# Row statistics computed inside the two mixtures, one exponential per mixture, and low parts of the first window length made on GpSimd

### What is the reference?

```python
x = x + _L0_gnn_ref(_layernorm(x))   # graph attention
x = x + _L0_ffn_ref(_layernorm(x))   # own layernorm, 8 experts of width 256, top 2, gelu
x = x + _L1_gnn_ref(_layernorm(x))   # two graph convolutions, then LSTMs over windows of 1, 2, 3, 4 nodes
x = x + _L1_ffn_ref(_layernorm(x))   # 8 experts of width 512, top 2, relu

# inside _L1_gnn_ref: the states of one window length feed the next
for p in range(1, MAX_SKIP + 1):
    last = _lstm_last(Wih[p - 1], Whh[p - 1], ..., h[:, :nw * p, :].reshape(Bv * nw, p, Hd))
    h = h.at[:, idx, :].set(last.reshape(Bv, nw, Hd))

# inside both mixtures
topk_scores, topk_idx = jax.lax.top_k(gate_scores, K)      # K = 2 of 8
topk_probs = jax.nn.softmax(topk_scores, axis=-1)
```

### Which lines change?

The bn_stats leave the stage that adds the features and the norm1 and norm3 stages go; both mixtures compute them in three batches (chunk 0; chunks 1 to 3; chunks 4 to 7). Chunk 1 is normalised after chunk 0 is placed, and the first prefix sum comes ahead of chunk 1 on TensorE. The softmax weights of all tokens are computed once, with one exponential. In the LSTM's first length GpSimd subtracts to make the low parts.

```diff
 # stage_graph_conv
-        with taking_statistics(c, "gc"):
-            add_features(c, f)
-            stage_row_stats(c, "norm3", False)
+        add_features(c, f)
 # add_features, VectorE
-                if wanted(1):
-                    dve.wait_ge(s["x_out"], done(g - 1))
-                    group_stats(dve, c, g - 1)
 # stage_lstm, GpSimd
+            for n in range(SHARES[2]):
+                split_share(2, n)
+            for i in range(3 * B // 2):
+                for t in plan[1, i][0]:
+                    z, n = q[t.par], width(t)
+                    pool.wait_ge(z["hi_ready"], t.splits + 1)
+                    pool.tensor_tensor(goal(h[1], t), as_goal(state[t.par][:, 0:n], t), goal(h[0], t).bitcast(F32), ALU.subtract).then_inc(z["lo_ready"], 1)
-            for p in range(2, MAX_WINDOW + 1):
+            for p in range(3, MAX_WINDOW + 1):
 # stage_lstm, VectorE, emit
+                if t.p <= 2 and t.splits:
+                    dve.wait_ge(z["lo_ready"], t.splits)
                 dve.tensor_tensor(state[par][:, 0:n], gate[GATE_O][par][:, 0:n], tc[par][:, 0:n], ALU.mult).then_inc(z["state_ready"], 1)
...
-                dve.wait_ge(z["hi_ready"], t.splits + 1)
-                dve.tensor_tensor(lo, made, hi.bitcast(F32), ALU.subtract).then_inc(z["lo_ready"], 1)
+                if t.p > 1:
+                    dve.wait_ge(z["hi_ready"], t.splits + 1)
+                    dve.tensor_tensor(lo, made, hi.bitcast(F32), ALU.subtract).then_inc(z["lo_ready"], 1)
 # stage_mixture
+    STATISTICS = [(0, 1), (1, 4), (4, CHUNKS)]
+    ROUNDS = 2 if affine else 1
 # TensorE
-                if n:
+                if n == 0:
+                    prefix(0)
+                elif n > 1:
                     prefix(n - 1)
 # ScalarE
-            act.activation(warm[:, :], c.ones[:, 0:1], ACT.Exp)
+            act.activation(warm[:, :], c.ones[:, 0:1], ACT.Sqrt)
+            def deviations(i):
+                begins, ending = STATISTICS[i]
+                cols = slice(begins * CT, ending * CT)
+                for n in range(ROUNDS):
+                    act.wait_ge(s["spread"], i * ROUNDS + n + 1)
+                    act.activation(sd[:, cols], v2[:, cols], ACT.Sqrt).then_inc(s["deviation"], 1)
             for n in range(CHUNKS + 1):
+                for i, (begins, _) in enumerate(STATISTICS):
+                    if begins == n:
+                        deviations(i)
...
-                if n:
-                    act.wait_ge(s["gap_ready"], n)
-                    act.activation(ex[:, :], gap[:, :], ACT.Exp).then_inc(s["exp_done"], 1)
                 if n in (1, 3):
                     split_hi(n - 1)
                     split_hi(n)
+            act.wait_ge(s["gap_ready"], CHUNKS)
+            act.activation(ex[:, :], gap[:, :], ACT.Exp).then_inc(s["exp_done"], 1)
 # VectorE
+            def statistics(i):
+                begins, ending = STATISTICS[i]
+                cols = slice(begins * CT, ending * CT)
+                if not affine:
+                    for t in range(begins * CT, ending * CT):
+                        last = tile_stats(dve, c, t)
+                    step(last)
...
+                root(dve.tensor_scalar(v2[:, cols], var[:, cols], EPS, None, ALU.add))
+                step(dve.reciprocal(c.rstd[:, cols], sd[:, cols]))
+            def begin_chunk(n):
+                for i, (begins, _) in enumerate(STATISTICS):
+                    if begins == n:
+                        statistics(i)
+                for g in range(n * PER, (n + 1) * PER):
+                    normalise(g)
+            begin_chunk(0)
             for n in range(CHUNKS):
-                if n + 1 < CHUNKS:
-                    for g in range((n + 1) * PER, (n + 2) * PER):
-                        normalise(g)
+                if 0 < n < CHUNKS - 1:
+                    begin_chunk(n + 1)
                 choose(n)
                 position(n)
-                weigh(n)
+                if n == 0:
+                    begin_chunk(1)
...
+            weigh()
 # build
         with taking_statistics(c, "att"):
             stage_attention(c)
-            stage_row_stats(c, "norm1", True)
-        recycle_semaphores(nc)
-        with taking_statistics(c, "mixture0"):
+            recycle_semaphores(nc)
             stage_mixture(c, c.scratch[0])
```

More of the change, by code:

```diff
@@ L817, in body @@
                     dve.tensor_tensor(xt, ps[:, par, :], xt, ALU.add).then_inc(s["x_out"], 1)
-                if wanted(1):
-                    dve.wait_ge(s["x_out"], done(g - 1))
-                    group_stats(dve, c, g - 1)
-            rounds(dve, c.GROUPS, 1, body)
+            rounds(dve, c.GROUPS, 0, body)
         @block.tensor
@@ L1170, in stage_mixture @@
         both, upto, place = (sb(n, [P, E, CT]) for n in ("both", "upto", "place"))
-        top1, top2, at1, at2, gap, ex, den = (sb(n, [P, CT]) for n in ("top1", "top2", "at1", "at2", "gap", "ex", "den"))
+        top1, top2, at1, at2 = (sb(n, [P, CT]) for n in ("top1", "top2", "at1", "at2"))
+        gap, ex, den = (sb(n, [P, TILES]) for n in ("gap", "ex", "den"))
+        mean2, half, sq, m2, var, sd, v2 = (sb(n, [P, TILES]) for n in ("mean2", "half", "sq", "m2", "var", "sd", "v2"))
         offset = sb("offset", [P, E])
@@ L1204, in stage_mixture @@
         H_BANK, SCORE_BANK, COUNT_BANK = 0, 2, 4
-        s = semaphores(nc, ctx, L, "numbered constants bias_zero bias_copied xn_ready transposed hT_ready routed step gap_ready exp_done row_sums offsets placed "
+        s = semaphores(nc, ctx, L, "numbered constants bias_zero bias_copied deviation spread xn_ready transposed hT_ready routed step gap_ready exp_done weighed row_sums offsets placed "
                        "listed split_hi split_lo biases_out turned x_hi_ready x_lo_ready up u_ready uhi_ready ulo_ready down y_ready y_turned goal_ready to_ready back_ready raw_in0 raw_in1 table_out0 table_out1 "
@@ L1208, in stage_mixture @@
                        + " first_in second_in both_in out_ready " + " ".join(f"made_in{i}" for i in range(NM)))
-        s.update({n: nc.alloc_semaphore(f"{L}_{n}") for n in [f"went{i}" for i in range(len(PARTS))] + [f"sent{i}" for i in range(NY)]
-                  + [f"stored{i}" for i in range(NT)]})
+        s = {**s, **{n: nc.alloc_semaphore(f"{L}_{n}") for n in [f"went{i}" for i in range(len(PARTS))] + [f"sent{i}" for i in range(NY)]
+                     + [f"stored{i}" for i in range(0 if affine else NT)]}}
         block = ctx.enter_context(nc.Block())
@@ L1548, in _ @@
             act.wait_ge(s["ulo_ready"], SLOTS * HC)
+            act.wait_ge(s["weighed"], 1)
             all_sent_back(act)
@@ L1566, in over, with root @@
                 return a.unsqueeze(2).broadcast_to(shape)
+            spreads = [0]
+            def statistics(i):
[5 more added lines that the diff above has]
+                    step(last)
+                me, mo, qe, qo = (c.halves[:, cols, j] for j in (1, 4, 2, 5))
+                def root(instruction):
+                    instruction.then_inc(s["spread"], 1)
+                    spreads[0] += 1
+                    dve.wait_ge(s["deviation"], spreads[0])
+                dve.tensor_tensor(mean2[:, cols], me, mo, ALU.add)
+                dve.tensor_tensor(half[:, cols], me, mo, ALU.subtract)
+                step(dve.tensor_tensor(m2[:, cols], qe, qo, ALU.add))
+                dve.tensor_scalar(c.mean[:, cols], mean2[:, cols], 0.5, None, ALU.mult)
+                step(dve.scalar_tensor_tensor(sq[:, cols], half[:, cols], 0.25, half[:, cols], ALU.mult, ALU.mult))
+                step(dve.scalar_tensor_tensor(var[:, cols], m2[:, cols], 1.0 / P, sq[:, cols], ALU.mult, ALU.add))
+                root(dve.tensor_scalar(v2[:, cols], var[:, cols], EPS, None, ALU.add))
+                step(dve.reciprocal(c.rstd[:, cols], sd[:, cols]))
+                if ROUNDS == 2:
+                    step(dve.tensor_tensor(sq[:, cols], var[:, cols], c.rstd[:, cols], ALU.mult))
+                    step(dve.tensor_tensor(m2[:, cols], sq[:, cols], c.rstd[:, cols], ALU.mult))
+                    root(dve.tensor_scalar(v2[:, cols], m2[:, cols], EPS, None, ALU.add))
+                    step(dve.reciprocal(half[:, cols], sd[:, cols]))
+                    step(dve.tensor_tensor(c.rstd[:, cols], c.rstd[:, cols], half[:, cols], ALU.mult))
             def normalise(g):
@@ L1590, in choose @@
                 pick(rest, top2, at2, second)
-                dve.tensor_tensor(gap[:, :], top2[:, :], top1[:, :], ALU.subtract).then_inc(s["gap_ready"], 1)
+                dve.tensor_tensor(gap[:, tiles], top2[:, :], top1[:, :], ALU.subtract).then_inc(s["gap_ready"], 1)
                 step(dve.tensor_tensor(both[:, :, :].rearrange("p e t -> p t e"), first[:, :, :], second[:, :, :], ALU.add))
@@ L1594, in choose, with weigh @@
                                        both[:, :, :].rearrange("p e t -> p (e t)"), 0.0, ALU.mult, ALU.add).then_inc(s["row_sums"], 1)
-            def weigh(n):
```

(23 more changed lines are left out.)

### What did one profiled run look like?

How to read it: one execution, slowest core, us unless ns; L and a number is a source line. 1 busy time by engine, 2 the same in 40 slices (tenths; PEclk the granted TensorE clock), 3 DMA queues, 4 the chain that set the end, 5 groups by cost and what they waited for, 6 DMA issues and landing times. The chain is left out here.

```text
span 1783.4 us, 24920 instructions
## 1 busy us (share of the span) xinstructions
PE 1292.7 (72%) x7424; PEld 1133.2 (64%) x7424; DVE 1137.1 (64%) x3007; ACT 897.9 (50%) x1519; POOL 835.5 (47%) x826
## 2 busy tenths in 40 slices
PE   2599995446656740379989769989955249999967
PEld 2499995334545530368878659888944237888847
DVE  6878884665646636643322497788776567777744
ACT  1388892115646633332222476666721117777746
POOL 1888881777777775100000010122004777777761
PEclk9899996557989985699999899999965559999988
DMA  5499600444656636011010499700003656888837
GB/s 193 106 271 269 141 1 25 124 129 150 194 158 186 190 100 202 30 36 35 24 48 24 121 270 270 173 1 1 1 19 123 210 182 201 260 258 259 251 119 273
DMA packets 243796, 250.96 MB, mean 141 GB/s; under 512 B 18400, under 2 KB 213728, under 8 KB 238048
## 3 DMA queue, kind: packets, MB, share of 16 engines
q1 hardware_dynamic: 224224, 207.59, 42.5%
q0 software_dynamic: 19456, 41.98, 6.6%
HBM read 125.18 MB, written 124.34 MB: 140 GB/s over the span
## 5 line engine op out<-in xcount | busy, mean ns | idle before, releaser
L987 POOL CAST ls_w_hi<-ls_raw 128x256 fp32r<-128x256 f32 (+1 forms) x10 | 6.1, 607 | 404.5 <-DMA ls_raw<-in_WhhT 285.4
L1340 POOL DMA_INDIRECT rows_out<-L1ex_back,L1ex_to x156 | 155.4, 996 | 54.5 <-issue 46.8
L1340 POOL DMA_INDIRECT rows_out<-L0ex_back,L0ex_to x156 | 156.8, 1005 | 47.6 <-issue 46.7
L404 POOL TENSOR_TENSOR att_e<-att_e,att_q 128x1024 f32<-128x1024 f32 x64 | 150.5, 2373 | 31.2 <-ACT att_e L462 31.2
L1333 POOL DMA_INDIRECT rows_in<-L1ex_made,L1ex_pos x128 | 130.1, 1016 | 57.1 <-issue 38.7
L1333 POOL DMA_INDIRECT rows_in<-L0ex_made,L0ex_pos x128 | 126.0, 984 | 58.1 <-issue 38.7
L1512 ACT ACTIVATE L1ex_u<-L1ex_ps,L1ex_wt 128x512 f32<-128x512 f32 x156 | 107.5, 689 | 58.4 <-PE L1ex_ps L1416 51.1
L1416 PE MATMUL L1ex_ps<-L1ex_x_hi,L1ex_wt 128*128 128x512 f32 x312 | 130.5, 419 | 5.1 <-DVE L1ex_x_lo L1671 3.7
L1087 PE MATMUL ls_ps<-gc_y_hi,ls_w_hi 128*128 128x344 f32 (+2 forms) x334 | 111.9, 335 | 28.8 <-ACT ls_go L1020 18.2
L1679 DVE TENSOR_TENSOR L1ex_u_lo<-L1ex_u,L1ex_u_hi 128x512 fp32r<-128x512 f32 x156 | 108.4, 695 | 36.1 <-ACT L1ex_u_hi L1514 30.8
L512 PE MATMUL att_ps<-att_Wh,att_pT 128*128 128x129 f32 x1024 | 126.2, 276 | 2.7 <-ACT att_pT L481 2.7
(11 more groups left out here) (343 smaller groups left out, 3968.9 us busy)
## 6 DMA issues: line engine op xcount, KB each, us to landing
rows_in<-unused_row SPq DMA_DIRECT2D x16, 4224.0 KB, 36.8
L1ex_wt<-split_weights SPq DMA_DIRECT2D x39, 1028.0 KB, 7.2
L0ex_wt<-split_weights SPq DMA_DIRECT2D x39, 516.0 KB
L0ex_rows<-rows_in SPq DMA_DIRECT2D x39, 264.0 KB, 2.9
L1ex_rows<-rows_in SPq DMA_DIRECT2D x39, 264.0 KB, 3.5
L0ex_made<-rows_out SPq DMA_DIRECT2D x16, 512.0 KB, 7.8
gc_adj<-in_adjT SPq DMA_DIRECT2D x16, 512.0 KB, 3.6
split_weights<-L1ex_wt SPq DMA_DIRECT2D x8, 1024.0 KB, 7.7
```

What stands on the lines that cost most here:

```text
L404: pool.tensor_tensor(e[i % NE][:, :], e[i % NE][:, :], q[i % NQ][:, :], ALU.add).then_inc(s["e_ready"], 1)
L987: pool.tensor_copy(w_hi[w][:, cols], raw[w][:, cols]).then_inc(s["next_hi"], 1)
L1340: pool.indirect_dma_start(d.made[:, :], bass.IndirectOffsetOnAxis(to[j % NY][:, k:k + 1], 0), back[:, j % NY, k * P:(k + 1) * P], None).th ...
```

### How long did it take before?

| | us |
|---|---|
| median of 3 runs | 1785.12 |
| the profiled execution's own time | 1785.1 |
| its span in the profile | 1783.4 |
| TensorE busy | 1292.7 (72%) |
| VectorE busy | 1137.1 (64%) |
| ScalarE busy | 897.9 (50%) |
| GpSimd busy | 835.5 (47%) |

### What was predicted before the run?

It took VectorE as nearly full in the LSTM's first length, GpSimd's first scatter as pacing the first mixture and TensorE's slots as setting the end: -6.5 - 2 + 5 is -3.5 us, giving 1781.5 us, range 1772 to 1789.

### Faster or slower?

The edit hardly moved the run time (-0.25%).

| | before | after |
|---|---|---|
| median of 16 runs, us | 1785.03 | 1780.39 |
| ratio | | 0.9975 (95%: 0.9968 to 0.9982) |
| the profiled execution's own time | 1785.1 | 1782.01 |
| its span | 1783.4 | 1780.3 |
| GpSimd busy | 835.5 | 868.3 |

The change saves 4.5 us (0.25%). What lies between the stretches is 1.1 us shorter after, in stages that the change leaves nearly as they were. So this one pair of profiles cannot say where the gain lies; the experiments can.

The account below looks back on a forecast made before the run.

Parts of the forecast that it names:

- a gain that was put 4 us too high: LSTM's first length: low parts leaving VectorE give back about 6.5 us over 12 pairs.
- a loss that was put over 4 us too high: Second mixture: TensorE starts on the slots about 5 us later than before, entered as +5 us.
- Low parts: LSTM's first length: without two low parts of 0.79 us a pair on VectorE, 12 pairs save about 6.5 us.
- the pace of a pair of items: LSTM's first length: a pair falls from 4.57 to 4.0 us; ScalarE's activations alone would set about 3.6 us.
- First mixture: It follows GpSimd's first scatter, about 4 us earlier; starving at chunk 1 eats half, so 2 us saved.
- the forecast starving at the second chunk of tokens: First mixture: GpSimd starving at chunk 1 eats half of the about 4 us by which its first scatter comes earlier.
- Second mixture: Its earlier start is given back in routing; TensorE starts on the slots about 5 us later and sets the end.
- the second batch of statistics: Second mixture's routing: batch two, 24 tiles in small steps and a trip to ScalarE, costs 7 us on the path.
- the third batch's square root: Second mixture: it stands behind ScalarE's weight splits that wait for DMA, ahead of the third chunk's choosing; no separate size.
- The first scatter: Second mixture: GpSimd's first scatter, before at 1355.5 us, comes 9 us earlier.
- the mixture's first work on VectorE: Second mixture: starts some 10 us earlier, with TensorE's transposes holding the adding at about 0.9 us a group.
- the first normalised tile: Second mixture: its first batch costs about 4 us, so this tile comes 6 us earlier.

### Why was the prediction right, and where it was not?

**The outcome.** The forecast was 1781.5 us in a range of 1772 to 1789; 1780.39 us was measured, 4.5 us (0.25%) below the kernel before. The direction and the total were right, but the total by luck: a gain that was put 4 us too high and a loss that was put over 4 us too high cancelled.

**The main cause** is two savings: the low parts of the LSTM's first window length leave VectorE, the fullest engine there, and the first mixture's routing starts without waiting for a statistics stage of its own. Each part of the change was undone or done alone; each price is a difference of ratios to the kernel before:

- low parts of the first window length on GpSimd: 2.5 us saved (undone, the kernel took 1782.49 us, ratio 0.9989 against 0.9975);
- the first mixture's statistics inside it: 2.5 us saved (undone: 1784.05 us, ratio 0.9989);
- one exponential for all tokens: about 1.6 us saved (alone on the kernel before: 1783.53 us, 0.9991, with an interval that includes no gain);
- the second mixture's statistics inside it: about 2.3 us lost (undone: 1778.66 us, ratio 0.9962, with an interval that overlaps the changed kernel's).

Together 4.3 us of the 4.5 measured. The first two are known to about 2 us each, an estimate from the widths of the intervals, so by the times alone they are barely told from nothing, but the profiles agree with both: the LSTM stage is 2.5 us and the first mixture 2.7 us shorter by the means. The last two are not told from nothing, and together they come to less than 1 us. The part that looked largest, bn_stats and a stage out of the way before the second mixture, shows no gain in the times.

**Low parts: wrong in size (6.5 us forecast, 2 to 2.5 measured).** The step that failed is the pace of a pair of items (the first length's work comes in 12 pairs), which the sum took as 4.0 us: it was 4.40 to 4.48, against 4.52 to 4.57 before. The profile before had shown that two cell products take 1.63 us instead of 0.93 beside GpSimd, and that slowing was counted too low. After, one of the pair's two casts goes from 0.47 to 1.25 us and the products from 0.93 to 1.85, so 1.7 us of delay stands against 1.6 us of subtractions removed. When GpSimd did one column only of each low part, with the same waits, casts and products fell back, the pair took 3.4 us and the kernel 1768.20 us: the sharing costs 12 us here. That the stage still gains over 2 us is read from the profiles only: from the first input gate to the first forget gate, which comes at the start of the second window length, it took about 65.0 us with the low parts on VectorE and 61.5 with them on GpSimd. The pairs, 0.12 to 0.15 us shorter each, give 1.4 to 1.8 of this. Most of the rest is the last pair: before, GpSimd's weight splits for the later lengths lay over it and it took 6.1 us, and now they come behind it. The Trainium skill, SBUF — State Buffer, section "SBUF: two separate sides", calls the pair of ports that the two engines share a lock: whichever instruction starts first holds it to its end, and the other waits. The trace agrees in the main: a state product that starts 0.17 us ahead of a subtraction keeps its 0.51 us, and the cast that starts 0.38 us behind it ends 0.33 us after it. As a whole cast takes 0.47 us, some 0.14 us of the cast's time did overlap. By the runs the move was still worth 2 us, against 14 (12.2 more) if the two had not met.

**First mixture: right (2 us forecast, 2.5 measured).** The forecast was that this mixture follows GpSimd's first scatter (routing places the tokens in 8 chunks, GpSimd scatters their rows, and then 39 slots of rows go through the experts), which would come about 4 us earlier, and that half would be lost again. This holds: the scatter came at 305.9 us instead of 310.2, and half of that was kept. But what eats the other half is less the forecast starving at the second chunk of tokens (0.7 us) than a wait for the first slot's result, 5.3 us in the profile after and 2.0 to 5.2 in three others, because the last chunk was placed 6.7 us later. It had not been seen that TensorE's start could bind here too; when ScalarE's square roots were put ahead of its weight splits, that wait vanished, and from attention's end to GpSimd's last scatter back it took 395.4 us instead of 396.3 to 398.1.

**Second mixture: the mechanism right, the size wrong (TensorE's start on the slots 5 us later forecast; the last placed chunk, which lets it start, 0.3 us later measured, counted from the first added feature group).** Everything named is in the trace: the second batch of statistics costs 6.6 us on the path (1340.3 to 1346.8), the second chunk no longer overlaps the first, and the third batch's square root waits behind the weight splits. The last chunk is placed after 153.5 us instead of 153.2, so the head start is given back, but no more. The steps that failed are two terms. The first scatter came 11.7 us earlier counted so (35.9 us behind the first added group instead of 47.6), where 9 was forecast: the mixture's first work on VectorE began 12.1 us earlier where some 10 were taken, and its first batch cost 3.2 us instead of 4, so the first normalised tile came 8.9 us earlier and not 6. And 12.0 us of lead were lost on the way to the last chunk, where the sum took 14 (from 9 earlier to 5 later). Both errors went the same way, 2.7 and 2 us. The root's place alone is worth 3 us in this mixture: put ahead of the splits, in both mixtures, the kernel took 1774.76 us, 5.6 less.

**What the prediction did not see: the second mixture has two limits.** It held that TensorE sets the end from its start on the slots. But the last slots need the rows of all 128 scatters. With the statistics outside and one exponential, the last chunk was placed 4.8 us sooner, yet in the profile TensorE then stood 5.5 us waiting for rows that GpSimd had not scattered, and the slots lost 8.0 us there. In another profile with the same second mixture (one exponential alone) it was 1.6 us of waiting and 1.8 lost, as GpSimd's scatters ran faster in it. With the statistics inside, TensorE waited 0 to 1.7 us. That the earlier first scatter of the change is what keeps GpSimd ahead fits this, but no run tests it by itself.

**What stays open.** Whether the second mixture's statistics gain or lose where they are now is open: undoing them gave 0.9947 to 0.9976 against 0.9968 to 0.9982, and the profiles point both ways. The prices come from undoing one part at a time; with two limits in one stage they need not be the same in another order. Of the 3.5 us that the LSTM saves in the first length the stage keeps 2.5; a trace after shows GpSimd's weight splits over the second length, with two state products at 0.76 and 0.78 us instead of 0.52, but no run tests what that costs.

### What carries over to other kernels?

Work that moves from a full VectorE to an idle GpSimd is not free: look for rows in which the two already meet, take the slowed duration for every VectorE instruction that would start while the moved work runs, if rows show its kind slowed (here products of two SBUF inputs; the casts turned out to be slowed too), and put delay against relief before hoping for the next engine's pace. Before giving a stage a head start, list all that must be there when its consumer starts (here the last placed chunk and the last scatter) and follow each; an in-order engine's place for a short instruction (a 0.2 us root behind a split that waits for DMA) can cost more than the work that was moved. And where the effects are some 2 us, one pair of profiles does not carry a decomposition: the same stretch moved by up to 2.5 us between executions, and a stage with a wait for another engine by 7.

### What did the runs show of the hardware?

- A GpSimd subtraction of 348 columns (1.30 us) and VectorE instructions that start during it nearly take turns: a cast of 0.47 us took 1.23 to 1.31 us and two products of 0.93 us together 1.85 to 1.89 us, and the cast ended 0.33 us after the subtraction. A product that had started 0.17 us before the subtraction kept its 0.51 us. A subtraction of one column (0.40 us) left them at 0.47 and 0.50 to 0.52 us.
- GpSimd's indirect scatters go out at one every 1.26 us (0.96 busy, 0.30 issue) whether or not their data are ready long before, so the 284 of a mixture take at least 358 us, as an estimate from these rows. The stream took 368 us in the first mixture before, where GpSimd waited for next to nothing behind its first scatter, and up to 393 us in a second mixture, where it waited for results. A few scatters took 1.44 us and more, and how many differs between executions of the same code.
- TensorE was granted its full clock, stood idle for 5.5 us, and was then granted 0.50 of it (1.2 GHz of 2.4) for the 4.3 us behind; products of 512 columns took 0.63 us instead of 0.39.
